# Reading the residual straight from a four-deep x2 instead of a DMA copy, in a cross-attention and FFN kernel, with loops unrolled by four

## What was changed

`x2` gets four slots instead of two, indexed by `c.place`, the chunk's number modulo 4. The final add in `finish` reads `x2` itself. The copy `keep`, its buffer `x2_late` and its two semaphores are gone. The write of x2 now waits, instead of for the layer norm of two chunks before and for the copy, for the final add of four chunks before. The body of the loop holds four steps in place of two, so the loop makes two passes in place of four; it still begins at step 8.

```diff
 LAST_LAG = 6
-LOOP_FROM = (LAST_LAG + 3) // 2 * 2
+UNROLL = 4
+LOOP_FROM = 8
...
         if self.i is not None:
-            return Chunk(self.i * 2 + c, c % 2, self.i + c // 2)
-        return Chunk(c, c % 2, c // 2) if 0 <= c < CHUNKS else None
+            return Chunk(self.i * UNROLL + c, c % 2, self.i * (UNROLL // 2) + c // 2, c % UNROLL)
+        return Chunk(c, c % 2, c // 2, c % UNROLL) if 0 <= c < CHUNKS else None
...
-    with engine.Fori(0, (CHUNKS - LOOP_FROM) // 2) as i:
-        for u in range(2):
+    with engine.Fori(0, (CHUNKS - LOOP_FROM) // UNROLL) as i:
+        for u in range(UNROLL):
             step(Step(LOOP_FROM + u, i))
...
-        x2 = sb("x2", [128, 2, NT, D])
+        x2 = sb("x2", [128, UNROLL, NT, D])
...
-        x2_late = sb("x2_late", [128, 2, NT, D])
...
-            def keep(c):
-
-                wait_apart(sp, s_x2, c.number + 1)
-                if c.has(2):
-                    sp.wait_ge(s_out, c.number - 1)
-                sp.dma_start(x2_late[:, c.slot], x2[:, c.slot]).then_inc(x2_kept[c.slot], 16)
...
-                for task, lag in ((load_x, 0), (load_ctx, 0), (store, 6), (load_res, 2), (keep, 5)):
+                for task, lag in ((load_x, 0), (load_ctx, 0), (store, 6), (load_res, 2)):
...
             def residual(c):
                 dve.wait_ge(s_attn, c.number + 1)
                 dve.wait_ge(res_loaded[c.slot], 16 * c.turn + 16)
-                if c.has(2):
-                    dve.wait_ge(s_xn2, c.number - 1)
-                    dve.wait_ge(x2_kept[c.slot], 16 * c.turn)
-                vec.tensor_tensor(x2[:, c.slot], bank3[:, 0:TOK].rearrange("p (t d) -> p t d", t=NT), x_res[:, c.slot],
+                if c.has(UNROLL):
+                    dve.wait_ge(s_out, c.number + 1 - UNROLL)
+                vec.tensor_tensor(x2[:, c.place], bank3[:, 0:TOK].rearrange("p (t d) -> p t d", t=NT), x_res[:, c.slot],
                                   ALU.add).then_inc(s_x2, 1)
...
             def finish(c):
                 dve.wait_ge(s_out_unit, c.number + 1)
                 dve.wait_ge(s_out_ps, c.number + 1)
-                dve.wait_ge(x2_kept[c.slot], 16 * c.turn + 16)
...
-                                                    x2_late[:, c.slot, t], ALU.mult, ALU.add)
+                                                    x2[:, c.place, t], ALU.mult, ALU.add)
                 last.then_inc(s_out, 1)
```

More of the change, by code:

```diff
@@ L55 @@
 LAST_LAG = 6
-LOOP_FROM = (LAST_LAG + 3) // 2 * 2
+UNROLL = 4
+LOOP_FROM = 8
+assert LOOP_FROM > LAST_LAG and (CHUNKS - LOOP_FROM) % UNROLL == 0
 QUANT_AT, TRANSPOSE_AT = 0, 1
@@ L93, with __init__ @@
 class Chunk:
-    def __init__(self, number, slot, turn):
-        self.number, self.slot, self.turn = number, slot, turn
+    def __init__(self, number, slot, turn, place):
+        self.number, self.slot, self.turn, self.place = number, slot, turn, place
     def has(self, n):
@@ L215, in build @@
         s_table, s_wqkvo, s_w12, s_conv = sem("s_table"), sem("s_wqkvo"), sem("s_w12"), sem("s_conv")
-        x_loaded, ctx_loaded, res_loaded, x2_kept, out_stored = (
-            [sem(f"{n}{i}") for i in range(2)] for n in ("x_loaded", "ctx_loaded", "res_loaded", "x2_kept", "out_stored"))
+        x_loaded, ctx_loaded, res_loaded, out_stored = (
+            [sem(f"{n}{i}") for i in range(2)] for n in ("x_loaded", "ctx_loaded", "res_loaded", "out_stored"))
         s_apart = sem("s_apart")
@@ L338, in norm @@
                 for t in range(NT):
-                    last = pool.tensor_scalar(xn[:, c.slot, t], src[:, c.slot, t], neg_m[:, c.slot, t:t + 1],
+                    last = pool.tensor_scalar(xn[:, c.slot, t], src[:, t], neg_m[:, c.slot, t:t + 1],
                                               rs[:, c.slot, t:t + 1], ALU.add, ALU.mult)
@@ L349, in norm1 @@
             def norm1(c):
-                norm(c, x_in, neg_m1, rstd1, s_rstd1, s_xcT_ps, xn1, s_xn1)
+                norm(c, x_in[:, c.slot], neg_m1, rstd1, s_rstd1, s_xcT_ps, xn1, s_xn1)
             def variance2(c):
@@ L358, in norm2 @@
             def norm2(c):
-                norm(c, x2, neg_m2, rstd2, s_rstd2, s_xr, xn2, s_xn2)
+                norm(c, x2[:, c.place], neg_m2, rstd2, s_rstd2, s_xr, xn2, s_xn2)
             def prob(c):
@@ L465, in stats @@
                 for t in range(NT):
-                    last = vec.bn_stats(st[:, c.slot, t], src[:, c.slot, t])
+                    last = vec.bn_stats(st[:, c.slot, t], src[:, t])
                 last.then_inc(s_st, 1)
@@ L480, in stats1 @@
                     dve.wait_ge(s_mv1, c.number - 1)
-                stats(c, x_in, st1, s_st1)
+                stats(c, x_in[:, c.slot], st1, s_st1)
             def moments1(c):
@@ L567, in stats2 @@
                     dve.wait_ge(s_mv2, c.number - 1)
-                stats(c, x2, st2, s_st2)
+                stats(c, x2[:, c.place], st2, s_st2)
             def moments2(c):
```

## What the kernel has to compute

```python
# x, ctx: (64, 64, 128) fp32; 16 heads of 8; hidden size 512
def xattn(queries, keys, values, wq, wk, wv, wo):
    Q, K, V = ...                                   # projections, (B, H, Dh, L)
    corr = irfft(rfft(Q) * conj(rfft(K)), n=L)      # over L
    top_vals, top_idx = top_k(corr, 4)
    w = softmax(top_vals)
    out = sum(w[..., i] * V rolled by top_idx[..., i] along Dh)
    return out @ wo

def ffn(x, w1, conv_w, conv_b, w2):
    h = bit_linear(x, w1)                           # int8-like rounded x, ternary w1
    h = silu(depthwise_conv1d(h, conv_w, conv_b))   # 3 taps along L
    return bit_linear(h, w2)

x = x + xattn(layernorm(x), ctx, ctx, wq, wk, wv, wo)   # this sum is x2
x = x + ffn(layernorm(x), w1, conv_w, conv_b, w2)       # x2 is needed again here
```

## Where the time went without the edit

| | |
|---|---|
| median of 3 runs | 226.07 us (224.76, 226.07, 226.43) |
| profiled execution | span 224.9 us |
| PE (TensorE matmul) busy | 184.0 us, 82% |
| DVE (VectorE) busy | 182.9 us, 81% |
| ACT (ScalarE) busy | 136.6 us, 61% |
| POOL (GpSimd) busy | 135.4 us, 60% |
| DMA queue of loads, stores and copies | 17.7% of 16 engines' span |
| copy of x2, median from issue to landing | 2.2 us, x16, 128 KB each |
| share of the copy in the chain that ended last | 3.1% |

### One profiled run, no edit

The page is one execution under the profiler, slowest core; times in us unless marked ns, Lnnn a source line. Parts: engine busy times, 40 slices in busy tenths (PEclk is TensorE's granted clock), DMA queues, the critical chain, the costliest instruction groups (busy, mean ns, idle before and its releaser), DMA issues.

```text
span 224.9 us, 5343 instructions
## 1 busy us (share of the span) xinstructions
PE 184.0 (82%) x1484; PEld 156.5 (70%) x1484; DVE 182.9 (81%) x770; ACT 136.6 (61%) x258; POOL 135.4 (60%) x312
## 2 busy tenths in 40 slices
PE   0688796969998989898999899989999957784522
PEld 0567684858897969797878787878788846573421
DVE  1657675589999999989999999999999998667641
ACT  0323353377776767676767676767776756474821
POOL 4033779837777768676867686868685646442000
PEclk9999999799999999999999999999999999589975
DMA  6602120300122212120303030303011120101010
GB/s 186 172 1 75 45 69 3 92 4 1 54 67 54 67 32 84 40 82 27 90 27 89 23 93 24 93 23 93 23 47 39 35 64 8 48 1 47 0 47 23
DMA packets 22177, 11.78 MB, mean 52 GB/s; under 512 B 2448, under 2 KB 21904, under 8 KB 22160
## 3 DMA queue, kind: packets, MB, share of 16 engines
q1 hardware_dynamic: 22160, 11.59, 17.7%
HBM read 7.39 MB, written 2.10 MB: 42 GB/s over the span
## 4 chain that ended last, share of the span: by engine, by line
PE 39%; DVE 26%; issue 12%; POOL 8%; ACT 7%; DMA 4%; DVEq 1%; SPq 1%; POOLq 0%; ACTq 0%
PE bank L886 5%; PE bank L901 5%; PE bank L815 5%; DVE y L608 4%; PE bank L841 4%; DMA x_late<-x 3%; DVE am L628 3%; PE bank L803 3%; DVE st L466 2%; PE bank L912 2%; POOL xr L399 2%; DVE top_i L503 2%; PE bank L869 2%; PE bank L920 2%; DVE res L653 2%
## 5 line engine op out<-in xcount | busy, mean ns | idle before, releaser
L752 ACT ACTIVATE hr<-bank,round_s,scale_s 128x512 f32<-128x512 f32 x32 | 23.2, 773 | 9.7 <-DVE scale_s L637 9.5
L717 ACT ACTIVATE y<-bank,conv_bias,taps 128x256 f32<-128x256 f32 x48 | 25.5, 576 | 4.1 <-PE bank L886 2.7
L912 PE MATMUL bank<-tab,h 128*128 128x128 f32 x128 | 18.0, 286 | 12.2 <-ACT h L739 12.0
L886 PE MATMUL bank<-xqT,w1T 128*128 128x256 f32 x96 | 27.5, 397 | 0.5 <-ACT xqT L707 0.5
L912 PEld LDWEIGHTS bank<-tab,h 128*128 128x128 f32 x128 | 14.4, 146 | 17.4 <-ACT h L739 17.4
L399 POOL TENSOR_SCALAR xr<-xn,scale_s 128x128 f32<-128x128 f32 x32 | 11.6, 372 | 21.5 <-DVE scale_s L591 21.5
L331 POOL TENSOR_TENSOR rstd<-var,neg_half 128x2 f32<-128x2 f32 x32 | 22.8, 713 | 2.7
L901 PE MATMUL bank<-xqT,w1T_tap 128*128 128x256 f32 x96 | 23.9, 385 | 0.0
L601 DVE SCALAR_TENSOR_TENSOR y<-bank,taps,y 128x252 f32<-128x252 f32 x48 | 20.6, 460 | 3.9 <-ACT y L717 3.9
L326 POOL TENSOR_SCALAR var<-mv 128x2 f32<-128x2 f32 x32 | 11.9, 373 | 19.4 <-DVE mv L474 17.0
L628 DVE TENSOR_REDUCE am<-bank 128x2 f32<-128x1024 f32 x16 | 19.4, 1213 | 4.4 <-PE bank L912 4.4
(11 more groups left out here) (96 smaller groups left out, 475.1 us busy)
## 6 DMA issues: line engine op xcount, KB each, us to landing
x_in<-in_x SPq DMA_DIRECT2D x16, 128.0 KB, 2.2
ctx_in<-in_ctx SPq DMA_DIRECT2D x16, 128.0 KB, 2.3
x_res<-in_x SPq DMA_DIRECT2D x16, 128.0 KB, 2.3
x_late<-x SPq DMA_DIRECT2D x16, 128.0 KB, 2.2
result<-res SPq DMA_DIRECT2D x16, 128.0 KB, 1.9
w_in<-in_L_ffn_w SPq DMA_DIRECT2D x2, 256.0 KB, 3.9
tab<-in_table SPq DMA_DIRECT2D x1, 292.0 KB, 3.5
wq_s<-in_L_xattn_wq SPq DMA_DIRECT2D x1, 64.0 KB, 3.3
```

The source lines that it names most:

```text
L717: last = sc.activation(y[:, c.slot, j], hid_tile(j), ACT.Identity, bias=conv_bias[:, j:j + 1], scale=taps[:, j, 1:2])
L752: last = sc.activation(hr[:, c.slot, t], bank67[:, t], ACT.Identity, bias=round_s[:, 0:1], scale=scale2_s[:, c.slot, t:t + 1])
L886: last = mm(hid_tile(j), w1T[:, j], xqT[:, c.slot, :, 1:L + 1], start=True, stop=True)
L912: last = tr(bank67[:, t, j * 128:(j + 1) * 128], h[:, c.slot, j, t * 128:(t + 1) * 128], ident)
```

## Measured

The kernel now needs 1.0% more time.

The changed kernel takes 229.25 us (median of 20 runs, 226.98 to 232.32), the kernel before 225.88 us (median of 20, 224.31 to 227.58). The ratio is 1.0103 with a 95% interval of 1.0074 to 1.0132: slower by about one per cent.

What follows compares the result with a forecast made beforehand. The prediction took VectorE to set the pace, with TensorE close behind. Its gains of 1.3 + 0.3 + 0.3 = 1.9 us took 226.07 us to 224.2 us, between 222.2 and 226.2.

Steps and rivals of the forecast that it cites:

- rival: Bringing in the longer loop body stalls every engine about 1.5 us at each of two pass entries: about 227.5 us; chance 0.06.
- the gain of 0.3 us from two jumps back fewer: At the seams between loop passes: a step there lasts about 0.15 us longer, so two seams fewer give 0.3 us.
- the 0.3 us for register arithmetic: In the loop's steps: register arithmetic shared over more steps and one wait less give 0.3 us.
- The gain of 1.3 us from dropping the copy: VectorE's residual add no longer waits for the copy, 0.48 us in the loop and 0.79 us in step 17: 1.3 us.

## Review

### Why the prediction was wrong

**The measured outcome, 229.25 us in place of 225.88 where 224.2 was predicted, has one main cause, and the prediction had it only as a rival, with a chance of 0.06 for slower by over 1%.** Unrolling by four made VectorE's loop body about 290 instructions long, in place of 152. When VectorE jumped back to its head, the engine stood still 2.10 us and, one task later, 1.73 us, while packets of instructions came in, three in 6.5 us; the step around the jump lasted 14.74 us where such a step had lasted 11.41. In this stage VectorE sets the pace, so most of the stall went into the end time. With four steps in the loops and nothing else changed, the step around the jump grew by 4.1 us and the kernel took 229.73 us against 226.46; with four steps in VectorE's loop alone, 229.93 us. The changed kernel with its first four looped steps written out, so that nothing jumps back, took 226.05 us. The kernel before with its two-step body padded to 292 instructions stalled at each of its three jumps; padded to 212 it took 225.65 us against 225.50 and did not stall. That the instructions are what VectorE waits for is read from these packets and from the sequencer, 2.9 us on its way from jump to head; that the length of the body decides is shown by the runs.

**The step that failed is the gain of 0.3 us from two jumps back fewer.** The prediction took the price of a jump (its "seam" between two passes) as it was in the kernel before, 0.15 us, and multiplied it by a smaller number of jumps. That price held for a body of 152 instructions. At about 290 one jump cost about 3.3 us in the changed kernel. The expected 0.3 us less became 3 us more: two cheap jumps were saved, and the one that was left became dear. An estimate from the traces: the forecast of 224.2 us missed by 5.1 us taken by the medians and by 4.0 us taken by the ratio (1.0103 x 225.88 = 228.2), and this term holds 3.6 us of it. The rest was not taken apart; candidates are the 0.3 us for register arithmetic that did not come and 0.7 us in two steps, each about 0.35 us longer than before, with a wait of 0.40 us in each whose cause is open.

**The rival was named with about the right size and given too small a chance.** The prediction said that a longer body might cost every engine about 1.5 us at each start of a pass, 3 us together, and put the end at 227.5 us. The total is about right and the place is not, so that the two agree is luck. Entering the loop for the first time cost nothing (that step lasted 11.3 us); only the jump back cost, and it cost two stalls of about 2 us in a row. And it struck one engine: TensorE's sequencer was back at its head 0.3 us after its jump, with the longest body of all (776 instructions in the trace, 368 of them matmuls). A chance of 0.06 for slower by over 1% was too low for a change that doubles the body of the engine that sets the pace.

**The gain of 1.3 us from dropping the copy was right in kind, and its size is not proved.** The wait of the residual add for the copy is gone from the trace. With the copy dropped and the loops left at two steps (a kernel that adds another chunk's residual), the kernel took 225.61 us against 226.46, a ratio of 0.9968 with an interval of 0.9918 to 1.0018. That agrees with 1.3 us and also with nothing. A loss above 0.4 us from it is ruled out, and with the four slots and their new wait in place but no jump back the kernel took 226.05 us.

**The 0.3 us for register arithmetic and one wait less did not show.** The prediction allowed it because the written-out step 16 is 0.5 us shorter than a step of the loop. With four more steps written out, full steps lasted 11.30 us, as long as the loop's 11.27 to 11.41. Step 16 took 10.8 us in either form, and VectorE has 44 instructions in it in place of 49. Sixty more queue instructions per pass of VectorE cost nothing either. The sequencer has that much time to spare behind the arithmetic.

**The clock is a companion here.** Between 123.0 and 127.5 us, while VectorE mostly stood, TensorE was busy for 1.80 of 4.50 us in the changed kernel, and from 127.8 to 131.2 us its granted clock was 0.50, that is 1.2 GHz:

```profile
123.00:127.50 4.50, 1.80 (x19) 1.61 (x17) 1.70 (x8) 1.62 (x4) 1.65 (x3) 1.00 0.01 4
127.80:131.20 3.40, 3.40 (x23) 3.14 (x21) 3.12 (x14) 2.63 (x5) 2.60 (x6) 0.50 0.00 0
```

At the end of that stretch VectorE waited for TensorE:

```profile
131.46 0.61 DVE L645 SCALAR_TENSOR_TENSOR res<-bank,out_unit,x 128x128 f32<-128x128 f32 x2 [0.54 <-PE bank L920]
```

The two stalls together are 3.83 us and the step grew by 3.3 us, so they cover the growth by themselves. What the slower clock does to the end time was not measured.

The Trainium skill, "Runtime: NRT & Kernel Launch", section "Instruction fetch mechanics", says that prefetch is sequential and that a taken branch whose target isn't in the current window of pages has to fetch the page before execution can go on. The traces agree: straight code with 11 instruction packets between 97 and 165 us shows no stall, and the jump back shows 2.10 and 1.73 us. The same section gives most engines room for 512 instructions in blocks of 256 (16 KiB) and TensorE for 2048. A body of about 290 is shorter than 512; here it did not stay, and one of 212 did, so the measurement goes before a reading of that room as room for a whole body. How much of it still holds the head at a jump back, these runs do not show. For TensorE the trace agrees, as its 776 stayed.

By the width that the Trainium skill gives for an instruction ("Vector Engine (DVE) Microarchitecture Reference", section 1.2: 64 bytes), 290 instructions are an estimated 18.6 KB. The q14 packets of the changed kernel's page are 0.14 MB in 17, about 8 KB each, and three of them came in the 6.5 us after the jump.

### What to carry to other kernels

Before a loop is unrolled further, count the instructions of its body on each engine, semaphore and register instructions with them: on VectorE a jump back cost 0.15 us at 152 instructions, no more than 0.2 us at 212 (steps of 11.4 and 11.2 us), and 3.3 to 4.4 us at 290 to 297. The price of a jump read from a short body must not be carried over to a long one, and the engine to look at is the one that sets the pace. Where two changes come together, as a buffer and a loop do here, time each alone: the buffer was harmless, and the loop it called for cost the time.

### What the runs showed of the hardware that I had not expected

- A jump back to a VectorE body of 290 to 297 instructions stalls twice, 1.7 to 2.3 us each in the unrolled kernels and 2.65 to 2.80 and then 1.85 to 1.88 us in the padded one. The second stall comes after one or two instructions of arithmetic, as if the code came in pieces that do not overlap; in the changed kernel three packets came 2.4 us apart. Where between 212 and 290 instructions the limit lies, and whether it depends on where the body begins in memory, stays open.
- Instructions that are brought in along straight code cost nothing visible in the kernel without a jump back, even 11 packets in 68 us. In the changed kernel two waits of 0.40 us in straight code stay unexplained.
- Sixty semaphore increments more per pass of VectorE's loop of two steps (212 in place of 152 instructions) were free; with 140 more per pass a step away from the jump was 1.3 us longer.
- TensorE jumped back over 776 instructions and was at the head of its loop 0.3 us later.
